# Attention scores and probability products issued in pairs of quads, with a fourth probability place

**Trace summary.** How to read it: one execution, slowest core, us unless ns; L and a number is a source line. 1 busy time by engine, 2 the same in 40 slices (tenths; PEclk the granted TensorE clock), 3 DMA queues, 4 the chain that set the end, 5 groups by cost and what they waited for, 6 DMA issues and landing times. The chain is left out here.

```text
span 1907.7 us, 21928 instructions
## 1 busy us (share of the span) xinstructions
PE 1771.8 (93%) x7374; PEld 833.8 (44%) x7397; DVE 1627.4 (85%) x2464; ACT 1359.3 (71%) x2005; POOL 192.0 (10%) x160
## 2 busy tenths in 40 slices
PE   7879999899999999899998999999999999989894
PEld 2433454435444354443544344443554335543342
DVE  5898988898899988999888988889889998889722
ACT  2887678875887758876788758887588776887321
POOL 0000021001011020110200101100201102011202
PEclk8759999899998999999998999989999899989997
DMA  6613432234312442033422343124430244210000
GB/s 162 187 61 106 92 121 81 85 94 111 110 46 85 100 127 100 24 112 91 131 88 85 77 99 130 56 74 111 127 98 25 96 94 133 99 40 29 17 18 23
DMA packets 70645, 169.04 MB, mean 89 GB/s; under 512 B 14129, under 2 KB 26482, under 8 KB 70514
## 3 DMA queue, kind: packets, MB, share of 16 engines
q1 hardware_dynamic: 66050, 150.83, 27.4%
q0 software_dynamic: 4480, 16.78, 2.5%
HBM read 99.89 MB, written 17.33 MB: 61 GB/s over the span
## 5 line engine op out<-in xcount | busy, mean ns | idle before, releaser
L1114 ACT ACTIVATE scores<-scores,negmax 128x1024 f32<-128x1024 f32 x480 | 549.0, 1145 | 157.9 <-DVE negmax L1418 155.8
L1373 DVE TENSOR_TENSOR ground<-ground,edge 128x1024 f32<-128x1024 f32 x512 | 595.4, 1218 | 52.7 <-ACT ground L1091 52.6
L1091 ACT ACTIVATE ground<-SP 128x1024 f32<-128x1024 f32 x512 | 497.1, 1026 | 200.5 <-PE SP L659 195.7
L1418 DVE CUSTOM_DVE_ANT_0 scores<-SP,bias 128x1024 f32<-128x1024 f32 x472 | 566.4, 1221 | 57.8 <-PE SP L522 33.2
L659 PE MATMUL SP<-qst,kst 97*128 97x512 f32 x1024 | 381.3, 480 | 6.4 <-ACT ground L1091 2.1
L522 PE MATMUL SP<-kst,qst 96*128 96x512 f32 x896 | 357.7, 495 | 20.2 <-DVE negmax L1418 19.7
L659 PEld LDWEIGHTS SP<-qst,kst 97*128 97x128 f32 x1024 | 177.7, 202 | 254.2 <-ACT ground L1091 204.2
L682 PE MATMUL GP<-ground,vals 128*32 128x512 f32 x2048 | 281.8, 623 | 3.0 <-DVE ground L1373 2.7
L522 PEld LDWEIGHTS SP<-kst,qst 96*128 96x128 f32 x896 | 158.0, 190 | 160.2 <-issue 72.7
L1672 POOL TENSOR_SCALAR small<-mv 128x4 f32<-128x4 f32 x16 | 9.7, 605 | 847.4 <-DVE mv L1299 847.4
L1114 ACT ACTIVATION_READ_ACCUMULATOR scores<-scores,negmax 128x1 f32 x480 | 90.2, 188 | 0.0
(11 more groups left out here) (153 smaller groups left out, 2012.6 us busy)
## 6 DMA issues: line engine op xcount, KB each, us to landing
adj_n<-in_adj SPq DMA_DIRECT2D x64, 512.0 KB, 4.3
turned<-in_adjT SPq DMA_DIRECT2D x32, 512.0 KB, 4.4
kst<-adj_t SPq DMA_DIRECT2D x120, 128.0 KB, 2.4
qst<-scores SPq DMA_DIRECT2D x84, 128.0 KB, 2.4
xT<-in_xT SPq DMA_DIRECT2D x8, 1024.0 KB, 8.0
qst<-final SPq DMA_DIRECT2D x128, 64.0 KB, 2.0
adj_t<-in_adjT SPq DMA_DIRECT2D x16, 512.0 KB, 3.9
x1c<-in_adjT SPq DMA_DIRECT2D x16, 512.0 KB, 3.5
```

The source lines that it names most:

```text
L1091: act.activation(probs[q % PSLOTS][:, 2 * hp:2 * hp + 2, :], SP[p % 2][:, :].rearrange("p (h n) -> p h n", h=2), ACT.Exp).then_inc(s["prob ...
L1114: act.activation(tile, tile, ACT.Exp, scale=-1.0, bias=negmax[:, h, t:t + 1], accum_out=rowsum[:, h, t:t + 1]).then_inc(s["exp_made"], 1)
L1373: dve.tensor_tensor(tile, tile, bc(edge[:, t, j % NH * HALF:(j % NH + 1) * HALF], [P, 2, HALF]), ALU.min).then_inc(s["prob_masked"], 1)
L1418: dve.tensor_tensor_reduce(out=tile, in0=bank[:, :], in1=bias[t % BIAS_SLOTS][:, :], scale=-1.0, scalar=-NEG_INF, op0=ALU.add, op1=ALU.min ...
```

**Old kernel.**

| what | value |
|---|---|
| median of 3 runs | 1908.69 us (1905.04 to 1910.1) |
| the profiled execution | 1909.26 us, its span 1907.7 us |
| mean granted TensorE clock | 0.948 |
| TensorE busy (products) | 1771.8 us, 93% |
| VectorE busy | 1627.4 us, 85% |
| ScalarE busy | 1359.3 us, 71% |
| load of xT, as large as x1 (1024 KB) | 8.0 us from issue to landing |

**Computes.**

```python
q = (x @ Wq + bq).reshape(b, n, H, HD)          # H = 8, HD = 32
k = (x @ Wk + bk).reshape(b, n, H, HD)
v = (x @ Wv + bv).reshape(b, n, H, HD)
scores = jnp.einsum('bnhd,bmhd->bhnm', q, k) * scale
scores = jnp.where((adj == 0)[:, None, :, :], -inf, scores)
attn = jax.nn.softmax(scores, axis=-1)
h = jnp.einsum('bhnm,bmhd->bnhd', attn, v).reshape(b, n, d) @ Wo + bo
y = h + x                                        # then layer norm
...
agg = mean over the neighbours of each label     # einsum('dbmn,bnh->bmdh')
out = relu(agg @ Wd.T + bd)
r = sigmoid(out @ Wri.T + x @ Wrh.T + ...)       # gated update of x
z = sigmoid(out @ Wzi.T + x @ Wzh.T + ...)
n = tanh(out @ Wni.T + r * (x @ Wnh.T) + ...)
x = layernorm((1 - z) * n + z * x)
```

**Modification.** TensorE now issues eight score products (the quads q and q + 1) and then the products with the values of quads q - 2 and q - 1, sixteen probability products as the kernel's records count them, two for each. What else is due after quad q stands between the two quads, what is due after q + 1 between the two halves of quad q + 1. A fourth probability place lies in the buffer of x1, in use up to quad 23; from quad 24 on there are three. The load of x1 moves from the start of the stage to behind the products of quad 23. The quads at which the projections are issued change.

```diff
-PROJECT_AT = (8, 11, 14, 17, 20, 23, 26, 28)
-PSLOTS = 3
+PROJECT_AT = (8, 10, 12, 14, 18, 20, 22, 26)
+PSLOTS = 4
...
+LAST_FOURTH = 23
+PLACE = [q % PSLOTS for q in range(LAST_FOURTH + 1)] + [q % (PSLOTS - 1) for q in range(QUARTERS * NT - LAST_FOURTH - 1)]
+FORMER = [max([f for f in range(q) if PLACE[f] == PLACE[q]], default=None) for q in range(QUARTERS * NT)]
...
-                 for i in range(PSLOTS)]
+                 for i in range(PSLOTS - 1)]
+
+        probs.append(x1[:, :, :].rearrange("p (h t) d -> p h (t d)", h=GH))
...
                 def phase_a(b, more_to_come):
-                    if before:
-                        sp.wait_ge(s["rest_made"], up("rest_made", 0))
-                        sp.wait_ge(s["x1_saved"], up("x1_saved", 0))
-                        sp.wait_ge(s["x1T_ps"], up("x1T_ps", 0))
-                    else:
-                        sp.wait_ge(s["exp_made"], up("exp_made", 0))
-                    sp.dma_start(x1[:, :, :], a["x"][b].rearrange("(t p) d -> p t d", p=P)).then_inc(s["x1_in"], 16)
...
                     spread_sums(2)
+                    sp.wait_ge(s["pv_done"], up("pv_done", LAST_FOURTH + 1))
+                    sp.dma_start(x1[:, :, :], a["x"][b].rearrange("(t p) d -> p t d", p=P)).then_inc(s["x1_in"], 16)
...
-                                             probs[w % PSLOTS][:, h, :], start=(tw == 0), stop=(tw == NT - 1))
+                                             probs[PLACE[w]][:, h, :], start=(tw == 0), stop=(tw == NT - 1))
...
-                    for q in range(QUARTERS * NT + LAG):
+                    for q in range(0, QUARTERS * NT + LAG, 2):
                         turned_scores(q, 0)
                         turned_scores(q, 1)
+                        others(q)
+                        turned_scores(q + 1, 0)
+                        others(q + 1)
+                        turned_scores(q + 1, 1)
                         attend_values(q - LAG)
-                        others(q)
+                        attend_values(q + 1 - LAG)
...
-                            if q >= PSLOTS:
-                                act.wait_ge(s["pv_done"], up("pv_done", q - PSLOTS + 1))
+                            if FORMER[q] is not None:
+                                act.wait_ge(s["pv_done"], up("pv_done", FORMER[q] + 1))
+                            elif before and q == 3:
+                                act.wait_ge(s["rest_made"], up("rest_made", 0))
+                                act.wait_ge(s["x1_saved"], up("x1_saved", 0))
+                                act.wait_ge(s["x1T_ps"], up("x1T_ps", 0))
```

More of the change, by code:

```diff
@@ L1090, in phase_a @@
                                 act.wait_ge(s["st_ps"], up("st_ps", p + 1))
-                                act.activation(probs[q % PSLOTS][:, 2 * hp:2 * hp + 2, :],
+                                act.activation(probs[PLACE[q]][:, 2 * hp:2 * hp + 2, :],
                                                SP[p % 2][:, :].rearrange("p (h n) -> p h n", h=2), ACT.Exp).then_inc(s["prob_made"], 1)
@@ L1370, in phase_a @@
                                 dve.wait_ge(s["prob_made"], up("prob_made", p + 1))
-                                tile = probs[q % PSLOTS][:, 2 * hp:2 * hp + 2, :]
+                                tile = probs[PLACE[q]][:, 2 * hp:2 * hp + 2, :]
                                 dve.tensor_tensor(tile, tile, bc(edge[:, t, j % NH * HALF:(j % NH + 1) * HALF], [P, 2, HALF]),
```

**Estimate beforehand.** TensorE and VectorE were taken to share the attention stage's limit. Net losses of 5.8 us in each of seven graphs and about 13 us in the last, together 54 us, less a little VectorE hid before, gave 1957 us, range 1915 to 1988.

**Outcome.** Slower: a run takes 1.9% more time than it did.

The changed kernel takes 1946.09 us (median of 4 runs, 1944.1 to 1948.38), against 1909.39 us before on the same chip. The ratio is 1.0194, with a 95% interval of 1.0177 to 1.021: slower, by about 2%. The profiled execution has a span of 1946.7 us and a mean granted TensorE clock of 0.931, where it was 0.948.

What follows compares the result with a forecast made beforehand.

Steps and rivals of the forecast that it cites:

- The hole between the quads: Attention stage, pairs without a projection: TensorE waits some 0.7 us, then 0.2 us, for two score buffers, 0.9 us per pair.
- The eight pairs with a projection lose nothing: Attention stage: a projection of 1.42 us between two quads of scores fills TensorE's wait, so these pairs lose nothing.
- The grouping of the products: Attention stage, products with the values: grouping thirty-two by sixteen saves at most 0.1 us or so each, 1.6 us.
- The wait for a probability place: After quad 23, exponentials of quads 27, 29 and 31 wait for products issued behind their scores: 0.5 us each, 1.5 us.
- The late load of x arrives in time: Load of x behind quad 23's products: it has some 14 us, needs 8.0 us, and should arrive in time.
- The 41: Forecast loss over the first seven graphs, from a net 5.8 us in each.
- The 13: Forecast loss in the last graph, which has no projections and thirteen empty pairs: about 13 us.

**Why the prediction was right in direction and partly wrong in its steps.**

The forecast was 1957 us, in a range of 1915 to 1988, and slower with a chance of 0.80; measured were 1946.1 us, 36.7 us more than before.

The main cause is the order in pairs: eight scores in a row meet only two score buffers, so that TensorE stands until ScalarE has read one out, and the granted clock falls after such waits. With TensorE's order alone put back to quad by quad, and everything else left as changed, the kernel took 1896.5 us instead of 1946.1. The loss has two places, the first eight quads and the last eight, with a gain between them. With pairs kept up to quad 23 and put back behind it, the kernel took 1900.3 us: the loss in quads 0 to 7 (21.5 us against quad order) and the gain in quads 8 to 23 (15.4 us) nearly cancel there, and 45.8 of the 49.6 us go with the pairs of the last eight quads, where besides there are only three probability places.

- **The hole between the quads: right in kind, too dear, and its idle time right by luck.** I expected TensorE to wait 0.7 us and then 0.2 us for the two score buffers in a pair with nothing between; the trace has 0.70 and 0.18 us. But two readings behind it were late and made up for each other: I had the first quad's scores end at 1.43 us and the first buffer read out at 2.11 us. In the changed kernel the scores that began at 1096.52 ended at 1097.73 (1.21 us, a modelled end), and the exponential began after 0.84 and not 1.14 us, so that TensorE went on at 1.92 us:

```profile
1096.52 1.21 PE L661 MATMUL SP<-qst,kst 97*128 97x512 f32 x4
...
1097.36 2.93 ACT L1101 ACTIVATE ground<-SP 128x1024 f32<-128x1024 f32 x3 [0.46 <-PE SP L661]
1098.44 0.30 PEld L661 LDWEIGHTS SP<-qst,kst 97*128 97x128 f32 x2 [1.14 <-ACT ground L1101]
1098.44 0.73 PE L661 MATMUL SP<-qst,kst 97*128 97x512 f32 x2 [0.70 <-ACT ground L1101]
```

  So an empty pair loses less than the 0.9 us that I gave it: 5.35 against 4.77 us, or 0.58, and in the last graph, which has no projections, 5.33 against 4.54 us, or 0.79. The Trainium skill says in "Perfetto Trace Analysis", section "Matmuls", that independent matmul groups should rotate through different PSUM banks, so that ScalarE's or VectorE's reading of one overlaps the next group's matmuls. The trace agrees: with two buffers to rotate through, the third group (the two products for one buffer) has nothing left to overlap with, for 0.70 us.
- **"The eight pairs with a projection lose nothing": too cautious, this step failed.** They gain: a pair with a projection takes 5.62 us instead of about 6.24. The first quad's scores need 1.05 us up to the projection (1107.48 to 1108.53), where old ones needed 1.36 to 1.43 up to their products, in part because they had to wait for the second score buffer; the projection takes 1.32 instead of 1.42 us, and the two groups of products 1.85 instead of twice 0.99. With the pairs kept only where a projection stands, the kernel took 1879.7 us, 16.8 less than in quad order. In quads 8 to 23 the change therefore wins 8.3 us over before; I had it lose there.
- **The grouping of the products, 0.1 us for each of sixteen: about right.** Two groups in a row take 1.85 instead of 1.98 us, 0.13 us less.
- **The wait for a probability place: right in kind; what it brings was missing.** I gave 0.5 us to each of the quads 27, 29 and 31, 1.5 us per graph. With the fourth place used up to quad 27, which frees two of the three (x is then loaded for two of its eight tiles alone), the kernel took 1927.3 us: 18.8 us less, or 2.35 us per graph for two. An estimate of the waits alone is 1.2 us per graph for the two, near what I gave: quads 26 and 27 fall from 5.96 to 5.61 us, and quads 28 and 29 take 5.35 us without the wait, 6.19 with it at a clock of 1.00 (and with an added product), and 7.46 with it and the fallen clock. With the order in pairs and three places throughout, the time was 2033.7 us. The fourth place, then, is not an extra: the order in pairs is far slower without it.
- **What I left out: the clock.** Quads 28 and 29 took 7.45 us at a granted clock of 0.77, after TensorE had idled 0.29, 0.18, 0.76 and 0.18 us in short succession. With products without use in these holes the clock was 1.00 and the pair took 6.19 us. The last eight quads fell by it from 247.0 to 239.7 us over eight graphs, though quads 24 and 25 became 0.48 us longer; the whole kernel took 1941.5 instead of 1946.1 us, a difference that is not clear of the noise. The same happens at the start of the stage: in quads 0 to 7 TensorE is at the lower level for 108.9 us against 84.3 before, and for 84.3 again with the order alone put back; in quads 24 to 31 it is 30.7 us against none. Time at the lower level costs at most half of itself, so the 58.7 us more in the whole stage can stand for up to 29 of the 34.0 us that the stage lost up to its last product (an estimate, and an upper bound). The Trainium skill, "TensorE: Matmul & The Clock Gate", Part 1, says that the gate passes 4 or 8 of 8 clock pulses, by how busy TensorE has been. The trace agrees: filling the holes kept the upper level.
- **What I left out: the projections.** Moving the last one from quad 28 to 26 has its own worth. In quad order, the change's projections cost 7.1 us more in quads 8 to 23, where there is one more of them, and save 17.7 us behind (228.4 to 210.7 us over eight graphs), where there is one less; the median time is 13 us below before. Before, the products with the output weights waited 0.52 us until VectorE was done with the last projection:

```profile
1122.42 0.37 PE L622 MATMUL GP<-bo_rows,ones 3*128 3x512 bf16 x1 [0.52 <-DVE x1c L1284]
```

  This cause was read from the traces and not tried by itself; the late load of x and the fourth place were changed in the same kernel.
- **The late load of x arrives in time: right.** In the fifth graph it was issued at 1124.20 us, landed 6.3 us later, and x was first read at 1142.48 us.

In all, up to the start of the last product, quads 0 to 7 lose 23.7 us, quads 8 to 23 win 8.3 and the rest loses 18.6. From first to last score, the first seven graphs lost 26.5 us, for which I had 41, and the last one 94.71 - 82.56 = 12.2 us, for which I had 13. The 41 were too many because an empty pair costs less, the filled ones gain and the moved projections save; the fallen clock gave part of it back. The 13 came out in part by luck: an empty pair cost 0.79 us and not 0.9, but quads 12 and 13 took 6.97 us at a granted clock of 0.76, and quads 28 and 29 6.95 us, at 0.75.

Against quad order, the last eight quads lose 40.9 us up to the last score: 6.5 in quads 24 and 25, 1.2 in 26 and 27, 21.2 in 28 and 29, and 12.0 behind. How the loss in quads 0 to 7 divides is open in part. Its quads 6 and 7, which have no other work between them, lose 5.3 us over eight graphs; quads 2 to 5, where other work was put between two halves of a quad, lose 18.3 us, the longer time at the lower clock among it. No run took these apart.

**What to carry to other kernels.**

A longer run of one kind of product only pays if the consumer's buffers cover it: count the buffers against the run, and issue other work exactly where the producer would stand before a full buffer. Here the same order won 0.57 us in most pairs whose hole was filled and lost 0.6 to 0.8 us in empty ones, so it should be chosen pair by pair, which, with the rest of the change, took the kernel from 1909.4 to 1879.7 us. Where a buffer is freed by work issued behind the work that needs it, every round pays for it, and short waits that come close together can cost the clock besides.

**What the runs showed of the hardware that I had not expected.**

The granted clock fell without any long pause of TensorE. In the 6.2 us up to 1134 us it was busy 4.79 us, its longest idle stretch before its matmuls 0.76 us, and yet the next 4 us ran at a mean granted clock of 0.61. Most of the steady empty pairs, with 0.70 and 0.18 us of idle time, kept the clock at 1.00, but not all: in the last graph, where they follow each other without a filled one between, one took 6.97 instead of 5.33 us. Two stretches of that graph in the changed kernel (length, then busy us and instructions of PE, PEld, DVE, ACT, POOL; the granted clock; DMA share, GB/s):

```profile
1765.00:1772.00 7.00, 6.12 (x28) 1.86 (x24) 7.00 (x8) 3.88 (x4) 0.00 (x0) 0.76 0.33 113
1785.00:1790.00 5.00, 4.22 (x24) 1.46 (x23) 4.99 (x5) 3.52 (x5) 0.00 (x0) 1.00 0.00 0
```

The order of TensorE is the same in both; the first has DMA traffic (0.33 against 0.00) and the second none, and what tips the clock in the first stays open. Adding two products, of 256 and 512 columns, in the holes around quads 28 and 29, and one of 512 columns between quads 24 and 25, was enough to keep it at 1.00 over the last eight quads of all eight graphs. The order in pairs also lengthened the time at the lower level in the first eight quads, from 84.3 to 108.9 us over eight graphs.
